# Heads product of attention: one float32 product replaced by three float16 products, with the row maximum subtracted on TensorE

**Profiler page.** One profiled execution on the slowest core, in us unless ns is written; L12 is line 12 of the kernel. 1 busy time (PEld: TensorE's weight loads), 2 busy tenths in 40 slices (PEclk: granted clock), 3 DMA queues, 4 the chain that ended last, 5 costly groups with the idle time before them and its releaser, 6 DMA issues. The chain is left out here.

```text
span 1785.5 us, 35028 instructions
## 1 busy us (share of the span) xinstructions
PE 1646.1 (92%) x11736; PEld 1091.2 (61%) x11736; DVE 1440.4 (81%) x3318; ACT 822.1 (46%) x1451; POOL 398.5 (22%) x368
## 2 busy tenths in 40 slices
PE   4279999999988999999967999999999699999998
PEld 3157788778764544444424878778788344445444
DVE  8668999999977888888755898888888677777775
ACT  2156777777743333332214666666655333223332
POOL 5122232233103311111102133232320111111110
PEclk9689999999998999999987999999999699999999
DMA  9134334334311000000013433324333000000001
GB/s 286 42 72 102 90 71 106 90 72 103 92 40 48 1 1 0 0 0 0 0 28 80 103 72 93 91 67 106 74 85 78 24 13 24 23 23 23 23 23 36
DMA packets 89251, 102.91 MB, mean 58 GB/s; under 512 B 17698, under 2 KB 63588, under 8 KB 89188
## 3 DMA queue, kind: packets, MB, share of 16 engines
q1 hardware_dynamic: 89188, 102.09, 22.8%
HBM read 18.13 MB, written 8.40 MB: 15 GB/s over the span
## 5 line engine op out<-in xcount | busy, mean ns | idle before, releaser
L1379 ACT ACTIVATE stacked_qk<-psum,vectors 128x512 f32<-128x512 f32 x256 | 176.0, 687 | 339.3 <-PE psum L1415 337.3
L983 PE MATMUL psum<-values,mlp_w_hi 128*128 128x66 f32 x2048 | 279.0, 280 | 0.3
L1415 PE MATMUL psum<-modulated,mlp_w_hi 128*128 128x512 f16 x1024 | 264.9, 381 | 8.3 <-DVE mlp_w_lo L531 8.3
L1428 PE MATMUL psum<-stacked_qk,mlp_w_hi 128*128 128x512 f16 x1024 | 268.0, 379 | 0.0
L983 PEld LDWEIGHTS psum<-values,mlp_w_hi 128*128 128x128 f32 x2048 | 250.5, 193 | 0.5 <-issue 0.5
L1106 DVE TENSOR_REDUCE row_max<-psum 128x8 f32<-128x512 f32 x256 | 175.4, 685 | 30.6 <-PE psum L956 28.3
L849 ACT ACTIVATE mlp_w_hi<-psum 128x512 f32<-128x512 f32 x256 | 152.4, 595 | 101.0 <-PE psum L967 99.3
L1525 DVE TENSOR_TENSOR stacked_qk<-stacked_qk 128x512 f16<-128x512 f32 x256 | 177.2, 692 | 8.8
L1114 DVE TENSOR_TENSOR scores<-psum,row_max 128x512 f32<-128x512 f32 x256 | 174.8, 683 | 2.3 <-issue 0.5
L1415 PEld LDWEIGHTS psum<-modulated,mlp_w_hi 128*128 128x128 f16 x1024 | 100.5, 98 | 124.0 <-issue 11.6
L769 POOL TENSOR_TENSOR normed_or_scaled<-normed_or_scaled,modulation 128x512 f32<-128x512 f32 x56 | 57.2, 1043 | 523.8 <-DVE normed_or_scaled L1066 523.8
(11 more groups left out here) (148 smaller groups left out, 2711.4 us busy)
## 6 DMA issues: line engine op xcount, KB each, us to landing
stacked_qk<-split_qk SPq DMA_DIRECT2D x384, 128.0 KB, 2.3
stacked_qk<-split_qk SPq DMA_DIRECT2D x384, 64.0 KB, 2.0
x_tokens<-in_x SPq DMA_DIRECT2D x4, 2048.0 KB, 9.4
out_x<-x_tokens SPq DMA_DIRECT2D x16, 512.0 KB, 2.9
split_qk<-in_L_cond_ada_w SPq DMA_DIRECT2D x1, 1536.0 KB, 12.6
stacked_qk<-in_L_cond_Wada SPq DMA_DIRECT2D x2, 768.0 KB, 10.2
split_qk<-in_L_cond_fc_w SPq DMA_DIRECT2D x1, 1024.0 KB, 5.6
stacked_qk<-in_L_cond_fc_w SPq DMA_DIRECT2D x1, 1024.0 KB, 5.0
```

Source lines behind the costliest of these rows:

```text
L983: last = pe.matmul(out, pt32[:, u % 4, p * P:(p + 1) * P], m.vbd[:, t, pair * 2 * VC:(pair + 1) * 2 * VC], start=True, stop=True)
L1379: act.activation(act32[:, b % NG, :], m.psum[:, b % H_BANKS, :], func, bias=m.vcol(bias1, b), scale=1.0 / MLP_SCALE).then_inc(s_act, 1)
L1415: last = pe.matmul(m.psum[:, b % H_BANKS, :], w_1(w, k, b), m.ht[:, s.parity, h, k, :], start=(i == 0), stop=(i == len(terms) - 1))
L1428: last = pe.matmul(m.psum[:, Y_BANK[fo], :], w_2(w, j, fo), hid[:, h, j, :], start=(j == 0 and i == 0), stop=(j == JM - 1 and i == 2))
```

**Starting point.**

| what | value |
|---|---|
| median of 3 runs | 1785.04 us (1784.35 to 1787.35) |
| profiled execution, its time / its span | 1787.64 us / 1785.5 us |
| busy over the span: PE, DVE, ACT, POOL | 92%, 81%, 46%, 22% |
| granted TensorE clock, mean | 0.962 |
| heads product, L983, 128x66 float32, two records each | 2048 records, 279 ns mean |
| subtraction of the row maximum, L1114, DVE 128x512 | 256 times, 683 ns mean |
| exponential, L840 (layer 0), ACT 128x256 from SBUF | 256 times, 503 ns mean |
| copy of the transposed probabilities, L849, ACT 128x512 from PSUM | 256 times, 595 ns mean |
| ACT waiting for PE in 200 to 300 us, at L849 / L825 / L808 | 9.4 us / 7.3 us / 7.1 us |
| POOL waiting for DVE at L769 in the same stretch | 70.7 us |

**Task.**

```python
h = _modulate(_layernorm(x), shift_msa, scale_msa)
qkv = (h @ qkv_w.T + qkv_b).reshape(b, n, 3, H, HD).transpose(2, 0, 3, 1, 4)
q, k, v = (qkv[0], qkv[1], qkv[2])
attn = jnp.einsum('bhnd,bhmd->bhnm', q, k) * scale
attn = jnp.where(mask[:, None, :, :], attn, -1000000000.0)
attn = jax.nn.softmax(attn, axis=-1)
out = jnp.einsum('bhnm,bhmd->bhnd', attn, v)
x = x + gate_msa[:, None, :] * (out.transpose(0, 2, 1, 3).reshape(b, n, cdim) @ proj_w.T + proj_b)
```

**Modification.** The heads product becomes three float16 products: probabilities hi by values hi, hi by lo, and lo by hi. ScalarE writes the values' hi part from PSUM and VectorE the lo part. ScalarE still copies the transposed probabilities to SBUF in float32 and then rounds them to the hi part (for all eight units); GpSimd makes the lo part. The row maximum is kept in bfloat16 and is subtracted in PSUM by a matmul with minus the identity. The exponential then reads PSUM.

```diff
@@ self.* in Memory
-        self.vbd = sb("values", [P, TG, PAIRS * 2 * VC], F32)
+        self.vbd = sb("values", [P, TG, 2, PAIRS * 2 * VC], F16)
-        self.mx = sb("row_max", [P, 2, 2 * HP], F32)
+        self.mx = sb("row_max", [P, 2, 2 * HP], BF16)
+        self.negb = sb("minus_identity_bf16", [P, P], BF16)
@@ attention
-        pt32 = m.wm_h[:, :].bitcast(F32).rearrange("p (b n) -> p b n", b=4)
+        pt32 = m.wm_l[:, :].bitcast(F32).rearrange("p (b n) -> p b n", b=4)
+        pt = [m.pt[:, b] for b in range(2)] + [
+            m.wm_h[:, 4 * HP * P + b * 2 * HP * P:4 * HP * P + (b + 1) * 2 * HP * P].rearrange("p (h n) -> p h n", h=2)
+            for b in range(2)]
+        def value_block(h, part, ab):
+            v = m.vbd[ab * SEQ:(ab + 1) * SEQ, 2 * h:2 * h + 2, part, :]
+            return v.rearrange("p t (a s c) -> p t a s c", s=2, c=VC)[:, :, :, ab, 0:2 * HD]
+        ACT_HI = (0, 1, 2, 3, 4, 5, 6, 7)
-            return {"X": (s_scaled, 2 * g + k + 1), "V": (s_v32, 2 * g + k + 1), "Q": (s_ql, 2 * g + k + 1),
+            return {"X": (s_scaled, 2 * g + k + 1), "V": (s_vl, 2 * g + k + 1), "Q": (s_ql, 2 * g + k + 1),
@@ GpSimd
+            def probs_split(s, u):
+                n = UG * s.g + u
...
+                    pool.wait_ge(s_th, split_by_act(s.g, u))
...
+                if positive(n - 3):
+                    pool.wait_ge(s_out, n - 3)
...
+                pool.tensor_tensor(pt[u % 4][:, 1, :], pt32[:, u % 4, :], pt[u % 4][:, 0, :],
+                                   ALU.subtract).then_inc(s_tl, 1)
             def body(s):
                 for u in range(UG):
                     if u == 4 and s.has_next2:
                         shift(s.g + 2)
+                    probs_split(s, u)
@@ ScalarE
-            def v_copy(n, w, h):
+            def v_hi(n, w, h):
...
                 for ab in range(2):
-                    r = slice(ab * SEQ, (ab + 1) * SEQ)
-                    last = act.activation(v[r, :, :, ab, 0:2 * HD], ps[r], ACT.Copy)
-                last.then_inc(s_v32, 1)
+                    last = act.activation(value_block(h, 0, ab), ps[ab * SEQ:(ab + 1) * SEQ], ACT.Copy)
+                last.then_inc(s_vh, 1)
             def exp(g, u, parity):
...
                 act.wait_ge(s_sub, UG * g + u + 1)
+                if positive(UG * g + u - 1):
+                    act.wait_ge(s_tfull, UG * g + u - 1)
                 p = m.scores[:, u % 2, :]
+                ps = m.psum[:, S_BANK[u % 2], :]
...
-                    last = act.activation(v[:, :, ab, :], v[:, :, ab, :], ACT.Exp,
+                    last = act.activation(v[:, :, ab, :], pv[:, :, ab, :], ACT.Exp,
+            def probs_hi(s, u):
+                n = UG * s.g + u
+                act.wait_ge(s_t32, n + 1)
+                if positive(n - 3):
+                    act.wait_ge(s_out, n - 3)
+                act.activation(pt[u % 4][:, 0, :], pt32[:, u % 4, :], ACT.Copy).then_inc(s_th, 1)
@@ ScalarE, body
                     unit = ahead(s, u, 1)
                     if unit:
                         exp(*unit)
+                    if u in ACT_HI:
+                        probs_hi(s, u)
@@ TensorE
                 if positive(UG * g + u - 1):
-                    pe.wait_ge(s_sub, UG * g + u - 1)
+                    pe.wait_ge(s_prob, UG * g + u - 1)
...
+            def less_max(g, u):
+                pe.wait_ge(s_max, UG * g + u + 1)
+                pe.matmul(m.psum[:, S_BANK[u % 2], :].rearrange("p (a k) -> p a k", k=SEQ), m.negb[:, :],
+                          m.mx[:, u % 2, :].unsqueeze(2).to_broadcast([P, 2 * HP, SEQ]), start=False, stop=True,
+                          skip_group_check=True).then_inc(s_sub, 1)
             def heads(g, u):
...
-                pe.wait_ge(s_t32, n + 1)
+                pe.wait_ge(s_tl, n + 1)
...
-                    last = pe.matmul(out, pt32[:, u % 4, p * P:(p + 1) * P],
-                                     m.vbd[:, t, pair * 2 * VC:(pair + 1) * 2 * VC], start=True, stop=True)
+                    for i, (ph, vh) in enumerate(((0, 0), (0, 1), (1, 0))):
+                        last = pe.matmul(out, pt[u % 4][:, ph, p * P:(p + 1) * P],
+                                         m.vbd[:, t, vh, pair * 2 * VC:(pair + 1) * 2 * VC],
+                                         start=(i == 0), stop=(i == 2))
@@ TensorE, body
                     probs_t(s, u)
+                    unit = ahead(s, u, 1)
+                    if unit and not (s.first and u == 0):
+                        less_max(*unit[:2])
                     unit = ahead(s, u, 2)
                     if unit:
                         scores(*unit)
@@ VectorE
+            def v_lo(n, w, h):
+                ps = full(w).rearrange("p (t a c) -> p t a c", t=2, a=PAIRS)
+                dve.wait_ge(s_vh, 2 * n + h + 1)
+                for ab in range(2):
+                    last = dve.tensor_tensor(value_block(h, 1, ab), ps[ab * SEQ:(ab + 1) * SEQ], value_block(h, 0, ab),
+                                             ALU.subtract)
+                last.then_inc(s_vl, 1)
...
-            def less_max(g, u):
-                n = UG * g + u
-                dve.wait_ge(s_max, n + 1)
-                if positive(n - 1):
-                    dve.wait_ge(s_tfull, n - 1)
-                ps = m.psum[:, S_BANK[u % 2], :].rearrange("p (a k) -> p a k", k=SEQ)
-                dve.tensor_tensor(m.scores[:, u % 2, :].rearrange("p (a k) -> p a k", k=SEQ), ps,
-                                  m.mx[:, u % 2, :].unsqueeze(2).to_broadcast([P, 2 * HP, SEQ]),
-                                  ALU.subtract).then_inc(s_sub, 1)
```

More of the change, by code:

```diff
@@ L237, in _ @@
             pool.wait_ge(s_pool, 7)
-            pool.memset(m.vbd[:, :, :].rearrange("p t n -> p (t n)"), 0.0).then_inc(s_pool, 1)
-            v = m.vbd[:, :, :].rearrange("p t (a s c) -> p t a s c", a=PAIRS, s=2)
+            pool.memset(m.vbd[:, :, :, :].rearrange("p t h n -> p (t h n)").bitcast(F32), 0.0).then_inc(s_pool, 1)
+            v = m.vbd[:, :, 0, :].rearrange("p t (a s c) -> p t a s c", a=PAIRS, s=2)
             for ab in range(2):
@@ L362, in _ @@
             dve.tensor_copy(m.identb[:, :], m.identf[:, :])
+            dve.tensor_scalar(m.negb[:, :], m.identf[:, :], -1.0, None, ALU.mult)
             dve.tensor_tensor(m.pick[:, :], m.identf[:, 0:KD], m.identf[:, LO_ROW:LO_ROW + KD], ALU.add)
@@ L593, in attention, with split_by_act, split_by_pool @@
         t1 = m.tmp[:, :].rearrange("p (k n) -> p k n", k=KD)
-        pt32 = m.wm_h[:, :].bitcast(F32).rearrange("p (b n) -> p b n", b=4)
+        pt32 = m.wm_l[:, :].bitcast(F32).rearrange("p (b n) -> p b n", b=4)
[6 more added lines that the diff above has]
+        ACT_HI = (0, 1, 2, 3, 4, 5, 6, 7)
+        N_HI = len(ACT_HI)
+        def split_by_act(g, u):
+            return N_HI * g + sum(v <= u for v in ACT_HI)
+        def split_by_pool(g, u):
+            return (UG - N_HI) * g + u + 1 - sum(v <= u for v in ACT_HI)
         S_BANK, T_BANK, O_BANK, W_BANK = (0, 1), 2, (4, 7), (3, 5, 6)
@@ L619, in attention @@
         s_t32 = sem("probs_t_copied")
-        s_v32 = sem("values_copied")
+        s_th = sem("probs_t_hi")
+        s_pth = sem("probs_t_hi_pool")
+        s_tl = sem("probs_t_lo")
+        s_vh = sem("values_hi")
+        s_vl = sem("values_lo")
         s_out = sem("heads_full")
@@ L776, in modulated_lo @@
                                        ALU.subtract).then_inc(s_htl, 1)
+            def probs_split(s, u):
+                n = UG * s.g + u
+                if u in ACT_HI:
+                    pool.wait_ge(s_th, split_by_act(s.g, u))
+                else:
+                    pool.wait_ge(s_t32, n + 1)
+                if positive(n - 3):
+                    pool.wait_ge(s_out, n - 3)
+                if u not in ACT_HI:
+                    pool.tensor_copy(pt[u % 4][:, 0, :], pt32[:, u % 4, :]).then_inc(s_pth, 1)
+                    pool.wait_ge(s_pth, split_by_pool(s.g, u))
+                pool.tensor_tensor(pt[u % 4][:, 1, :], pt32[:, u % 4, :], pt[u % 4][:, 0, :],
+                                   ALU.subtract).then_inc(s_tl, 1)
             def body(s):
@@ L821, in v_copy @@
                 ps = full(w).rearrange("p (t a c) -> p t a c", t=2, a=PAIRS)
-                v = m.vbd[:, 2 * h:2 * h + 2, :].rearrange("p t (a s c) -> p t a s c", a=PAIRS, s=2)
                 for ab in range(2):
-                    r = slice(ab * SEQ, (ab + 1) * SEQ)
-                    last = act.activation(v[r, :, :, ab, 0:2 * HD], ps[r], ACT.Copy)
-                last.then_inc(s_v32, 1)
+                    last = act.activation(value_block(h, 0, ab), ps[ab * SEQ:(ab + 1) * SEQ], ACT.Copy)
+                last.then_inc(s_vh, 1)
             def exp(g, u, parity):
@@ L832, in exp @@
                 act.wait_ge(s_sub, UG * g + u + 1)
+                if positive(UG * g + u - 1):
+                    act.wait_ge(s_tfull, UG * g + u - 1)
                 p = m.scores[:, u % 2, :]
```

(45 more changed lines are left out.)

**Outcome.** Run time stayed within half a per cent, down by 0.24%.

The changed kernel takes 1779.79 us (median of 8 runs, 1778.77 to 1781.94) against 1784.12 us for the kernel before on the same chips (1781.16 to 1787.35): a ratio of 0.9976, 95% interval 0.9966 to 0.9986. That is 0.24% faster, 4 us, where 54 us were forecast.

A forecast was written before the change was run, and what follows sets the result against it. TensorE was taken to bound the attention, with ScalarE close beside it in layer 0. Gains of 21 us in layer 0 and 33 us in layer 1, MLPs untouched, gave 1785 - 54 = 1731 us, range 1706 to 1765.

The forecast's parts named there:

- What TensorE's work saves: Attention heads product: twelve float16 matmuls 0.35 us against 0.92, subtraction at most 0.26; net 2.5 us a group, 40 a layer.
- VectorE: the step that failed: Attention, per group: VectorE loses 8 subtractions of 0.683 us, gains four value subtractions of about that size, net 2.7 us less.
- the strongest way to the other side: Held PSUM bank, VectorE's order and late maximum chain cost TensorE 3 us a group beyond its saving: 1801 us; slower 0.10.
- ScalarE in layer 0: ScalarE reaches 23.6 us a group beside TensorE's 24.2, neither runs full: 25.4 us a group, 1.3 gained, 21 in the layer.
- Layer 1: ScalarE comes to 21.5 us a group, TensorE stays the bound; 2.1 of the 2.5 us gained, 33 us in the layer.
- GpSimd: fits: GpSimd gets 9.3 us a group on about 9 of 25 us, fitting into the two turns before the heads product.

**Why the prediction was wrong.**

The forecast was 1731 us, range 1706 to 1765. The time fell from 1784.12 to 1779.79 us, 4 us where 54 were forecast. A change of less than 2% counts here as none, to which the forecast gave a chance of 0.04.

**Main cause.** The two subtractions a half-group that make the lo part of the values on VectorE, new with the change, stand in VectorE's fixed order ahead of work that TensorE waits for: the gating (the projected attention output times its gate), which frees a PSUM bank and makes an operand of TensorE's transposes, and the row maximum. With them left out the kernel took 1734.25 us instead of 1779.79: 45.5 us, nearly all of the missing gain. With them TensorE waited 12.8 us in 300 us of layer 0 for VectorE's gating, without them not at all. They hold VectorE 4.2 us a group of layer 0 (2.8 us of work, 1.4 us of waiting for ScalarE ahead of it) and 4.5 us of layer 1. The waiting alone is free: with the wait kept and the subtractions left out the kernel took 1733.36 us. Work alone is not: stand-in work of 3.6 us a group of layer 0, with no wait and no bank held, gave 1760.14 us. The PSUM bank that is now held until VectorE has read it cost nothing in layer 1, where a group with the wait, the held bank and only a small operation took 25.38 us, against 25.39 with none of them.

**What TensorE's work saves: right.** The step said that twelve float16 matmuls take 0.35 us where the float32 product took 0.92, and that the subtraction takes at most 0.26. They take 0.37 and 0.22 us. The 2.5 us a group forecast were 2.6. That this saving counts one for one held only as far as VectorE followed.

**VectorE: the step that failed.** The prediction counted that VectorE "loses 8 subtractions" and "gains four value subtractions", "net 2.7 us less", and took it as relieved. VectorE's busy time did fall, though by less: in 300 us of layer 0 it is busy 254 us instead of 277, which is 23.0 us a group instead of 24.6, so 1.6 us less and not 2.7. But the subtractions of the maximum that left were spread evenly over the eight turns. What came stands in two blocks of 1.39 us, each behind a wait for ScalarE, one of them in the turn before the gating that TensorE is waiting for. The gating began 1.9 us after its projection had ended; it was 0.26 us in the kernel before, and 0.58 us with the wait kept and the subtractions left out. The prediction named this mechanism in its sentence on the strongest way to the other side and priced it at 3 us a group; it put nothing of it into its sum. The cost by group length, with the subtractions and without them, is 27.10 - 25.28 = 1.8 us in layer 0 and 26.88 - 25.39 = 1.5 us in layer 1.

The order of ScalarE and VectorE on this bank cannot simply be dropped. The Trainium skill, page "PSUM — Partial Sum Buffer", section "PSUM bank collisions raise a hardware error", states that two engines may not access one bank in the same group of 32 partitions at the same time, reads included. No run here shows this.

**ScalarE in layer 0: not what holds the kernel.** The step said that ScalarE comes to 23.6 us a group beside 24.2 on TensorE, that the two would hold each other up, and it took 25.4 us a group, 1.3 less than before. A group took 27.10 us, 0.4 more than before, and ScalarE is busy 22.6 us of it. Leaving out ScalarE's whole rounding of the probabilities, 5.1 us a group, gave 1779.77 us, no change. With VectorE's two subtractions left out a group took 25.28 us, near the forecast 25.4; whether that is for the reason given, ScalarE beside TensorE, was not run, so the agreement may be luck.

**Layer 1.** The step took 2.1 of the 2.5 us a group; 0.8 came. With the subtractions on VectorE left out it was 2.3.

**GpSimd: fits.** It was said to fit in before the heads product. None of TensorE's matmul waits in the two 300 us windows ends with GpSimd.

**The two halves need each other.** Three float16 products with the subtraction still on VectorE took 1827.19 us, since VectorE is then busy 47.4 of 50 us. The subtraction on TensorE with the float32 product took 1821.69 us. Each half alone loses 2%, together they gain 0.24%.

**What to carry to other kernels.**

Where engines run fixed orders, price new work by what stands behind it, not only by the engine's total: find the next operation of that engine which frees a buffer or makes an operand for the bounding engine, and compare the new hold ahead of it with the slack it had. Here, in a group of layer 1, a hold of 2.4 us was free, 3.8 us cost 0.7 us and 4.5 us cost 1.5, on an engine that is 85% busy. When a prediction names such a mechanism as the rival, put its likely size into the sum, since a saving on the bounding engine also takes away slack that the others had.

**What the hardware showed beyond this.**

VectorE operations with both inputs in SBUF were stretched while GpSimd worked. The same 64x512 subtraction took 691 to 1679 ns in one run; the one with an input from PSUM stayed at 682 to 699 ns in the changed kernel, beside as much GpSimd work. The Trainium skill, "GPSIMD Engine Reference", section "Specifications", says that GpSimd shares its SBUF interfaces with VectorE and that operations with two SBUF inputs contend; the trace agrees, with 2.38 us for a pair that takes 1.38 undisturbed. GpSimd was slowed as well, 1263 instead of 1043 ns for one of its operations in that run. A stand-in for VectorE's work should thus read from the same memories as the work that it replaces.

Small operations of VectorE can lose more than they seem to cost. A subtraction of 8 elements on 64 partitions, both inputs in SBUF, took 462 ns in the mean in layer 0 and 179 ns in layer 1 of the same run. In that run a copy of 8 elements on 128 partitions from SBUF to SBUF, 172 to 219 ns in the changed kernel, took 1144 ns in the mean in layer 0. One of them began 0.04 us after a GpSimd operation of 1.15 us had begun and ended 0.04 us after it. Which of VectorE's operations start beside GpSimd's shifts with every edit, so look at the unchanged ones too before reading a run's time.
